# Two transformer layers with a routed expert between them: another layout of Q's parts, of the stacks and of the order of work

## The edit

The parts of Q are stored once instead of three times, and the load repeats them; K's load repeats its rows in one transfer instead of three. The key mask's row is loaded with each step's stack, and the stacks have room for six steps in turn instead of eight. There are nine places for bias tiles instead of six. The bias of the hidden layer comes into a column per chunk and is added by ScalarE, in place of a matmul with split biases. The centring of batch 1 moves from before the attention into its tables, expert and second-layer weights are loaded later, and all four tables are new.

```diff
-BIAS_HEADS = 6
+BIAS_HEADS = 9
+STACKS = 6
 PE_ORDER = (
-    "......sssssssTTTTsss..ssTTTTsssTTTTs",
-    "ssssTTTTsssTTTTsssCsCsTTTsTssCTTTTs",
-    "ssCsssFsTTTsCTTTTTsssCsCTTTTsssCssTTTT",
-    "sssTTTTsssFCssCTTTTsTsTTTsssCsCsTTTTs",
+    ".s.ssss..ssTTTs...ssTsTTTTssssTTsT",
+    "sTs..sTsTsTCCCsssTTsTCsssTsFTsTsTsTT",
+    "sTsTsTTssssTTsTCCCsssTTsTCsssTTFs",
+    "sTsTTTsTsTsTsTsTTsTssCCCsssTTsTCss",
 ...
 DVE_ORDER = (
-    "............................m.....m.m.mr.m.m.m.r.m.m.mmmrmmmrm",
+    ".....................m.mmmr.m..mm.r..m.....m.m.m.mr.m.m.m.mr..",
 ...
-                        if s == 0:
-                            sp.dma_start(scratch_q[b][l, p].rearrange("j r n -> r j n"),
-                                         qk_parts[:, p, 0:1, :].to_broadcast([P, PARTS, S])).then_inc(parts_out, 16)
-                        else:
-                            sp.dma_start(scratch_k[b][l, p], qk_parts[:, p, 1, :]).then_inc(parts_out, 16)
+                        scratch = (scratch_q, scratch_k)[s]
+                        sp.dma_start(scratch[b][l, p], qk_parts[:, p, s, :]).then_inc(parts_out, 16)
 ...
+                if step >= STACKS:
+                    sp.wait_ge(scores_ready, TILES * (step - STACKS + 1))
                 for p in range(PARTS):
                     rows = slice(p * PARTS * HD, (p + 1) * PARTS * HD)
-                    sp.dma_start(k_stack[rows, heads, :], src[:, h0:h0 + G, :]).then_inc(stacks_in[i], 16)
+                    src = scratch_q[b][l, p:p + 1].rearrange("i (d h) n -> i d h n", h=H)[:, :, h0:h0 + G, :]
+                    sp.dma_start(q_stack[rows, heads, :], src.to_broadcast([PARTS, HD, G, S])).then_inc(stacks_in[i], 16)
+                src = scratch_k[b][l:l + 1].rearrange("a j (d h) n -> a (j d) h n", h=H)[:, :, h0:h0 + G, :]
+                sp.dma_start(k_stack[0:KP, heads, :], src.to_broadcast([PARTS, PARTS * HD, G, S])).then_inc(stacks_in[i], 16)
+                sp.dma_start(k_stack[KP:KR, heads, :],
+                             key_mask[ROW * b:ROW * b + 1, :].unsqueeze(1).to_broadcast([1, G, S])).then_inc(stacks_in[i], 16)
 ...
+                for c in range(FC):
+                    sp.dma_start(b1[:, l, c:c + 1], a[f"{n}_cond_b1"][0:1, c * P:(c + 1) * P].rearrange("a p -> p a")).then_inc(b1_in, 16)
+            sp.wait_ge(scores_ready, IB * TILES)
             for b, e in enumerate(experts):
 ...
+                        nc.scalar.activation(hidden[:, c, :], bank_of(("hid", n)), ACT.Identity, scale=1.0,
+                                             bias=b1[:, k // B, c:c + 1]).then_inc(hid_based, 1)
-                        nc.scalar.activation(gate[:, c % 2, :], bank_of(("hid", n)), ACT.Tanh, scale=0.851).then_inc(gate_ready, 1)
+                        nc.scalar.activation(gate[:, c % 2, :], hidden[:, c, :], ACT.Tanh, scale=0.851).then_inc(gate_ready, 1)
 ...
-                nc.tensor.matmul(bank, hid_bias[:, l, c * P:(c + 1) * P], ones_bf[:, :], start=True, stop=False)
-                nc.tensor.matmul(bank, w1[:, l, c * P:(c + 1) * P], y[:, :], start=False, stop=True).then_inc(hid_ready, 1)
+                nc.tensor.matmul(bank, w1[:, l, c * P:(c + 1) * P], y[:, :], start=True, stop=True).then_inc(hid_ready, 1)
 ...
             def dense():
+                centre(1)
+                yield
                 variance(1)
 ...
             key_mask_sums()
-            centre(1)
             values(0)
 ...
-            pe.wait_ge(key_rows_in, 16 * (1 + B))
             with pe.If(by_query > 0):
```

More of the change, by code:

```diff
@@ L67 @@
 PE_ORDER = (
-    "......sssssssTTTTsss..ssTTTTsssTTTTs",
-    "ssssTTTTsssTTTTsssCsCsTTTsTssCTTTTs",
-    "ssCsssFsTTTsCTTTTTsssCsCTTTTsssCssTTTT",
-    "sssTTTTsssFCssCTTTTsTsTTTsssCsCsTTTTs",
[L72 to L83, removed]
+    ".s.ssss..ssTTTs...ssTsTTTTssssTTsT",
+    "sTs..sTsTsTCCCsssTTsTCsssTsFTsTsTsTT",
+    "sTsTsTTssssTTsTCCCsssTTsTCsssTTFs",
+    "sTsTTTsTsTsTsTsTTsTssCCCsssTTsTCss",
+    "sTTFssTTsTsTTsTsTTsTsTsTsTCCCCsssTFsTsT",
@@ new lines @@
+    "s.TsT.ssTsT.ssTT.ssTsTTs.TsTsTTC.....C...C....CsssT",
+    "sTTssTs....sssT.Fss.sTTTsT.sssTTT.sTsT.CC.",
+    "sssTTT...CCsssTTFTTsTsTTssTsTTTsTssTsTTCCCCsTTFTTTTTT",
+    "sssTTsTsTssTTTsTsCCCCsssTFssTTsTs.T",
+    "sTs.sTsT.sTss.TTsTsTsT.CCs.....s.sssT..C....s",
+    "ssTTTTsssss....C.Fss.sTTsT.ssTsTTT.ssT",
+    "s.sTTTs.sTCC...CsssTTTCTsTFssTsTTsTTsTssTTsTTTTCCCCTTFT",
+    "sssTTsTssTsTTsTsTsTsTTTssTsCCCCss",
+    "sTFsTsTTs.sTTs.sTsTsT.sTsT.sTsTsTsT.CCC.....s.",
+    "sssT.s.CssTFsTsTsTTsTsTTsTsTsTsTTTs",
@@ L84 @@
+    "sTsTCCCCsssTFsTsTTsTTsTsTsTTsTsTsTsTTsCCCTTTCTTFTTTTTTTTTTTTCCCCF.............",
 )
 DVE_ORDER = (
-    "............................m.....m.m.mr.m.m.m.r.m.m.mmmrmmmrm",
[L88 to L102, removed]
+    ".....................m.mmmr.m..mm.r..m.....m.m.m.mr.m.m.m.mr..",
+    "mmmmrmmmmrmmmmrnmmmmr",
+    "mmmmrmmmmrmmmmrmmmnrm",
+    "mmmmrmmmmrmmmmrmmmmr",
+    "mnmmmrmmmmrmmmrmmnmmmr",
+    "mm.mmrmm.m.mrmm.m.r.mm..........mmmr",
+    "mmmmr.mmmnr..mmmm.r.mmmm.r.m.",
+    "m.mm.r......mnmmmmrmmmmrmmmrmn",
+    "mmmmrmmmmrmmmmrnmmmmr",
@@ L103 @@
+    "m.mmmr.m.mmmrm.m..mr..m..mmm.r.....m",
+    "mmmmrmmmr.n.m.mmm.r.mmmm.r.m",
+    "mm.m.rm.......mmmmrnmmmmrmmmmrn",
+    "mmmmrmmmmrmmmmrmmmmrn",
+    "mmmmrmm.mmrm.m.mmrmm.m.r...m.",
+    "m.mm.rmmnmmmrmmmmrmmmmr",
+    "mmmmrnmmmmrmmmmrmmmmrnn...........",
 )
 ACT_ORDER = (
[L106 to L121, removed]
+    ".........hEEE..E..hEEEEhEEEEhEEEhE",
+    "EEhcEEEEhEEEEEEhhEEEhE",
+    "EEhcEEEEEEEEhEEEEEhhE",
+    "EEhcEEhEEEEEEEEEEEEhhc",
+    "EhEE.EEhEEh.EEEhEEEEEEh.........",
+    "EEEEhhcE.EEEEhEEE.EhEhEE",
@@ L122 @@
+    "E....cEEEEEEEEEEEEEEEhhhc",
+    "EEhEEEEEEEEEEEEEEhhc",
+    "EhEEE.EEhEE.hEEEEEEh........hE.E",
+    "EEEhhc.hEEEEEEE.hEEEEhEh....E",
+    "EEcEEhEEEEEEhEEEEEEhc",
+    "EEEEEEhEEEEEEEEEEhhc",
+    "EhEEE.EEhEEE.hEEEEhEE........hEc",
+    "EhEEEEEhEEEEEEEEEEhhc",
+    "EhEEEEEEhEEEEEhEEEhE",
+    "EEcEEEEEEEEEEEEEEc..........",
 )
 POOL_ORDER = (
-    "...pppppppp",
+    ".p.ppppppp",
     "pppppppp",
@@ L129 @@
     "pppppppp",
-    "ppppp.ppp",
-    "ppppp.ppp.",
+    "pppp.pppp",
+    "pppp.pppp.",
+    "pppppppp",
+    "pppppppp",
+    "ppp.ppppp",
+    "pppp.pppp.",
+    "pppppppp",
     "pppppppp",
     "pppppp.pp",
[L134 to L138, removed]
     "pppppppp",
@@ L188 @@
 BEFORE = [("scalars", 0), ("centre", norm("ada", 0)), ("variance", norm("ada", 0)), ("cond", 0),
-          ("spread", norm("ada", 0)), ("q", 0), ("k", 0), ("keys", 0), ("centre", norm("ada", 1)), ("v", 0)]
-DENSE = [("variance", norm("ada", 1)), ("spread", norm("ada", 1)), ("cond", 1), ("q", 1), ("k", 1), ("v", 1),
+          ("spread", norm("ada", 0)), ("q", 0), ("k", 0), ("keys", 0), ("v", 0)]
+DENSE = [("centre", norm("ada", 1)), ("variance", norm("ada", 1)), ("spread", norm("ada", 1)), ("cond", 1), ("q", 1), ("k", 1), ("v", 1),
          ("rot", 0), ("rot", 1)]
@@ L252, in build @@
         bv = sb("bv", [P, 2, D])
-        hid_split = sb("hid_split", [2, PARTS, F], BF16)
-        hid_bias = sb("hid_bias", [P, 2, F], BF16)
+        b1 = sb("b1", [P, 2, FC])
         minus_half = sb("minus_half", [P, QT])
@@ L276, in build @@
         v = sb("v", [P, NI, QT, G, VC])
-        q_stack = sb("q_stack", [KR, B * H, S], BF16)
-        k_stack = sb("k_stack", [KR, B * H, S], BF16)
+        q_stack = sb("q_stack", [KR, STACKS * G, S], BF16)
+        k_stack = sb("k_stack", [KR, STACKS * G, S], BF16)
+        key_mask = sb("key_mask", [2 * ROW, S], BF16)[:, :]
         bias = sb("bias", [P, BIAS_HEADS, QT, S])
@@ L288, in build @@
         wq, wk = (ctx_tok[:, 2 * n:2 * n + 2, :, :].rearrange("p l i n -> p l (i n)") for n in range(2))
-        ctx_t, y, centred, squares = (sb(n, [P, S]) for n in ("ctx_t", "y", "centred", "squares"))
+        ctx_t, y, centred = (sb(n, [P, S]) for n in ("ctx_t", "y", "centred"))
+        squares = ctx_t
         work = sb("work", [P, FC + 2, S])
@@ L293, in build @@
         qk_parts = work[:, 2:2 + PARTS, :].bitcast(BF16).rearrange("p i (s n) -> p i s n", s=2)
-        hid_row = ctx_raw[0:2, :]
         mask_u8 = probs[:, 0, 0:2, :].bitcast(U8).rearrange("p c (t s) -> p (c t) s", s=S)
-        key_mask = probs[0:2 * ROW, 3, 0, :].bitcast(BF16)[:, 0:S]
         key_rest = probs[0:2 * ROW, 3, 1, :]
@@ L301, in build @@
         ctx_acc = ctx.enter_context(nc.psum_tensor("ctx_acc", [P, S], F32))
-        scratch_q = [nc.dram_tensor(f"scratch_q{b}", (2, PARTS, PARTS, P, S), BF16, kind="Internal").ap() for b in range(B)]
+        scratch_q = [nc.dram_tensor(f"scratch_q{b}", (2, PARTS, P, S), BF16, kind="Internal").ap() for b in range(B)]
         scratch_k = [nc.dram_tensor(f"scratch_k{b}", (2, PARTS, P, S), BF16, kind="Internal").ap() for b in range(B)]
@@ L316, in build @@
         qkv_in = [sem(f"qkv_in{l}") for l in range(2)]
-        attn_w_in, ffn_w_in, expert_in = map(sem, ("attn_w_in", "ffn_w_in", "expert_in"))
```

(93 more changed lines are left out.)

## The computation

```python
def layer(src, src_mask, timestep, attention_bias, ...):       # L0 and L3
    emb = silu(sin_emb(timestep)) @ W_ada + b_ada
    scale, shift = split(emb)
    x = ln(src) * (1.0 + scale) + shift
    q, k, v = heads(x @ Wq + bq), heads(x @ Wk + bk), heads(x @ Wv + bv)
    scores = where(src_mask, -inf, q @ k.T / sqrt(8) + attention_bias)
    ctx = merge(softmax(scores) @ v)
    x = x + (ctx @ Wo + bo)
    h = ln(x) * g2 + beta2
    z = h @ W1 + b1
    return x + (z * sigmoid(1.702 * z)) @ W2 + b2

def expert(x, idx, ...):                                       # L1
    h = gelu(x @ Wi[idx] + bi[idx])
    return ln(h @ Wo[idx] + bo[idx] + x) * gamma[idx] + beta[idx]

x = layer(x, L0); x = expert(x); x = rotate_pairs(x, theta, phi); x = layer(x, L3)
```

## Baseline

| what | value |
|---|---|
| median of 3 runs | 407.3 us (402.71 to 407.74) |
| profiled execution | 402.47 us, span 400.7 us |
| busy of the span | TensorE 355.0 us (89%), VectorE 288.4 (72%), ScalarE 229.6 (57%), GpSimd 150.0 (37%) |
| granted clock, mean | 0.957 |

### Profiler output for the unedited kernel

How to read it: one execution, slowest core, us unless ns; L and a number is a source line. 1 busy time by engine, 2 the same in 40 slices (tenths; PEclk the granted TensorE clock), 3 DMA queues, 4 the chain that set the end, 5 groups by cost and what they waited for, 6 DMA issues and landing times.

```text
span 400.7 us, 6706 instructions
## 1 busy us (share of the span) xinstructions
PE 355.0 (89%) x2202; PEld 209.4 (52%) x2202; DVE 288.4 (72%) x1022; ACT 229.6 (57%) x396; POOL 150.0 (37%) x156
## 2 busy tenths in 40 slices
PE   4725689999999999999889999998999999999566
PEld 2314266565656655566546446665566545556132
DVE  2551799879798687599757774999888687895132
ACT  3410265867768653956737457767677664768201
POOL 2205245545454342264434322625546333452010
PEclk9985689999999999999999999999999999999959
DMA  5889999999999840366999631788999654700000
GB/s 164 324 268 240 222 292 303 288 303 336 381 379 308 303 186 1 119 226 235 317 270 244 247 105 62 267 311 280 276 300 334 255 204 164 279 7 0 0 0 28
DMA packets 27571, 88.39 MB, mean 221 GB/s; under 512 B 5064, under 2 KB 15886, under 8 KB 19344
## 3 DMA queue, kind: packets, MB, share of 16 engines
q10 hardware_dynamic: 8936, 61.08, 44.2%
q1 hardware_dynamic: 18600, 26.86, 23.1%
HBM read 81.04 MB, written 6.82 MB: 219 GB/s over the span
## 4 chain that ended last, share of the span: by engine, by line
PE 73%; issue 12%; DVE 6%; DMA 4%; ACT 2%; POOL 1%; SPq 0%; POOLq 0%; ACTq 0%; DVEq 0%
PE ring L843 25%; PE ctx_acc L854 13%; PE score L833 13%; PE ring L745 4%; PE ring L796 3%; PE ring L715 2%; PE ring L701 2%; PE ring L695 2%; DMA k_stack<-scratch_k 2%; PE ring L807 2%; PE ring L753 2%; PE ring L708 1%; PE ring L744 1%; DMA scratch_k<-work 1%; PE ring L862 1%
## 5 line engine op out<-in xcount | busy, mean ns | idle before, releaser
L539 POOL TENSOR_TENSOR bias<-row_max,bias 128x512 f32<-128x512 f32 x128 | 132.3, 1049 | 173.9 <-DVE row_max L1153 173.3
L1153 DVE CUSTOM_DVE_ANT_0 bias<-score,bias 128x512 f32<-128x512 f32 x256 | 166.4, 685 | 20.2 <-issue 18.6
L631 ACT ACTIVATE probs<-ring 128x512 f32<-128x512 f32 x256 | 135.2, 602 | 56.9 <-PE ring L843 54.3
L843 PEld LDWEIGHTS ring<-const,bias 128*128 128x128 f32 x1024 | 114.7, 143 | 35.7 <-issue 25.7
L843 PE MATMUL ring<-const,bias 128*128 128x128 f32 x1024 | 129.2, 276 | 4.2 <-ACT bias L623 3.7
L833 PE MATMUL score<-k_stack,q_stack 73*128 73x512 bf16 x256 | 79.1, 388 | 7.9 <-DVE row_max L1153 7.0
L854 PE MATMUL ctx_acc<-probs,v 128*9 128x512 f32 x512 | 65.6, 594 | 0.0
L623 ACT ACTIVATE bias<-bias,row_max 128x512 f32<-128x512 f32 x64 | 46.0, 721 | 28.0 <-DVE row_max L1153 27.9
L833 PEld LDWEIGHTS score<-k_stack,q_stack 73*128 73x128 bf16 x256 | 28.0, 115 | 51.4 <-DVE row_max L1153 42.9
L1160 DVE TENSOR_SCALAR bias<-bias,row_max 128x512 f32<-128x512 f32 x64 | 46.1, 720 | 0.9
L496 POOL TENSOR_TENSOR rstd<-rstd,minus_half 128x4 f32<-128x4 f32 x10 | 10.3, 1028 | 48.6 <-DVE rstd L961 48.5
(11 more groups left out here) (106 smaller groups left out, 243.3 us busy)
## 6 DMA issues: line engine op xcount, KB each, us to landing
bias<-in_bias_dram ACTq DMA_DIRECT2D x58, 1024.0 KB, 7.7
bias<-in_bias_dram SPq DMA_DIRECT2D x6, 1024.0 KB, 10.1
scratch_q<-work SPq DMA_DIRECT2D x12, 384.0 KB, 3.9
q_stack<-scratch_q SPq DMA_DIRECT2D x16, 288.0 KB
k_stack<-scratch_k SPq DMA_DIRECT2D x48, 96.0 KB
scratch_k<-work SPq DMA_DIRECT2D x12, 128.0 KB, 4.1
w<-in_L_cond_W_dram SPq DMA_DIRECT2D x4, 256.0 KB, 31.5
x<-in_x_t_dram SPq DMA_DIRECT2D x2, 256.0 KB, 2.9
```

Source lines behind the costliest of these rows:

```text
L539: nc.gpsimd.tensor_tensor(tile, top.to_broadcast([P, S]), tile, ALU.subtract).then_inc(shift_pool, 1)
L631: nc.scalar.activation(probs_of(step, j, c), bank_of(("turn", n)), ACT.Exp, scale=-1.0).then_inc(probs_ready, 1)
L843: mm = nc.tensor.transpose(bank[:, t * P:(t + 1) * P], bias[:, head % BIAS_HEADS, t, c * P:(c + 1) * P], ident)
L1153: nc.vector.tensor_tensor_reduce(bias[:, slot, t, :], score[:, m % BANKS, :], bias[:, slot, t, :], 1.0, LOWEST, ALU.add, ALU.max, row_max[ ...
```

## A guess before measuring

Start-up bounds first, TensorE from about 55 to 373 us, then the serial tail. Terms 4 + 6 + 3 + 1.5 = 14.5 us take 407.3 to about 393 us, 8 in 10 between 385 and 402 us.

## Measured

New time over old: 1.1168, so slower.

| | before | after |
|---|---|---|
| median | 407.52 us (4 runs, 402.71 to 408.74) | 454.04 us (4 runs, 451.93 to 455.56) |
| profiled execution | 402.47 us, span 400.7 | 451.93 us, span 448.9 |
| ratio to before | | 1.1168, 95% interval 1.1077 to 1.126 |
| TensorE busy | 355.0 us | 352.1 us |
| HBM written | 6.82 MB | 3.67 MB |

The account below looks back on a forecast made before the run.

Parts of the forecast that it names:

- Start-up: Before about 55 us: scores begin at 34 to 36 us instead of 43.55, 8 us earlier, counted as 4 us.
- VectorE would eat half of it: At start-up: VectorE inherits about 5 us of batch 1's work, so only 4 of the 8 us count.
- The bias matmuls: In TensorE's work: sixteen matmuls at 423 ns, 6.8 us busy, vanish; about 6 us with overlaps, some 1.5 in the tail.
- Order of the tables: On TensorE: context groups gathered in threes or fours, so roughly two switches per row of sixteen go: 3 us.
- Smaller stores of Q: At idle scores and the stall near 200 us, where the next block's stacks arrive late: 1 to 2 us back.
- The way to the other side: Two more score waits per row, 19 us, and no start-up gain: about 416 us; slower by over 2%: 0.06.
- the stretch that the forecast calls TensorE's: From about 55 to 373 us: TensorE bounds the kernel, busy 19.3 to 19.8 of every 20 us.

Follow-up runs that it names:

- run 83: Not a run's label but a count: by 117 us the changed kernel with both stack loads spread had run 83 score tiles; it measured 419.01 us.
- run 74: Not a run's label but a count: by 117 us the kernel before had run 74 score tiles; its median was 407.52 us.

## Looking back

### Why the prediction was wrong

The prediction was 393 us, faster; measured were 454.0 us against 407.5 us before, a ratio of 1.1168.

**The step that failed.** The prediction priced the new stores of Q, as 1 to 2 us given back by the next block's stacks arriving sooner, and put the new loads of the stacks at nothing, without a reason. They cost 35 to 45 us. TensorE's waits for stacks ahead of scores, 0.9 us before, grew to 30.2 us.

**The main cause.** Q's and K's stacks are now loaded by narrow transfers, that is, by ones that repeat by an outermost dimension of 3, and these move about three packets at a time instead of up to twelve and more. Put alone into the kernel before, with its old tables, bias places and stacks, the new store and these loads took it from 406.5 to 452.1 us. With nothing but the same loads written as transfers of 8 and 24 rows, the changed kernel went from 454.0 to 419.0 us (below: with the loads spread); with K's load alone rewritten it was 435.9 us, and K's store had not changed at all. The changed kernel with the key row loaded once instead of with each step took 448.7 us, so the row is not the cause. In the trace of the changed kernel the stacks' 4096-byte packets spend 187.4 us with one to three in flight (before: 40.9 us). That this is a count of engines follows from the rule in the Trainium skill, page "DMA: Bandwidth & Descriptors", section "Why a DMA increments its semaphore by 16 and not by 1" (the largest number up to 16 that divides both sides' slowest dimension); the trace gives no engine's name, but the three in flight agree with it.

**How it costs 46 us.** A step's 144 packets of 4096 bytes over three carriers (DMA engines) are 48 each; at the traced mean of 178 ns that is an estimate of 8.5 us. The first of the second layer's steps took 23.3 us from its first packet to its last, while bias tiles moved beside it, and the next one 7.8 us, nearly alone; before the change it was 6.1 and 7.9 us. By these numbers the three carriers share their time with bias tiles, which fits the bias tiles being held up in turn. The first scores of the second layer, of either batch, therefore came late (TensorE waited 13.5 us near 240 us, where the last transfer had been issued 24.6 us earlier, and 8.4 us near 335 us). A bias tile came late too: loaded by an issue that took 10.66 us, it landed 34.5 us after that issue began, and TensorE waited 13.2 us near 75 us; with the loads spread no score waited over 0.9 us for a row maximum. And the issuing queue stood still, up to 11.18 us on a 4 KB transfer between 91 and 146 us, so that Wo, the weights of the attention's output projection, queued behind the stacks, was issued at 146.0 us instead of 72.1 us, and TensorE waited 20.3 us for it; 15.1 us of this wait stayed with the loads spread, so the new order of work and of the queue has a part in it. The granted clock fell with the holes: 0.894 on average against 0.957.

**Start-up, 4 us forecast.** The step "scores start at 34 to 36 us instead of 43.6" nearly held: 36.36 us in the changed kernel, itself 5.2 us late for the stacks, and 30.66 us with the loads spread. That VectorE would eat half of it did not show: by 117 us the version with spread loads had run 83 score tiles where the kernel before had run 74, nine more, by estimate some 11 us at 20 us for 16 tiles; which part of the change gave that lead was not tried. But the forecast stopped at the start-up and did not follow the same queue to the second batch's stacks and to Wo. With the loads spread, TensorE was at Wo's matmul by 117.5 us and waited 15.1 us for the weights, which had been issued at 101.3 us behind the second batch's stacks: the lead was handed back. With the weights issued ahead of the second batch's stacks, 419.0 us became 410.7 us, and with the three megabytes for the new bias places also moved behind the stores, 401.4 us.

**The bias matmuls, 6 us forecast.** They are gone (6.8 us of rows), but TensorE's busy time fell only from 355.0 to 352.1 us, and in the profiled execution of the 401.4 us version it is 355.1 us, at a mean granted clock of 0.926 against 0.957. A lower clock can hide such a saving: the kernel before with nothing but the new store and loads has the same work for TensorE, and it was busy 366.0 us at a mean clock of 0.913. How much of the 6 us is left in the time was not tried.

**Order of the tables, 3 us forecast.** Not separated. Groups of context matmuls do run in threes and fours, and a score ahead of them costs 0.31 us.

**Smaller stores of Q, 1 to 2 us forecast.** HBM writes fell from 6.82 to 3.67 MB, but the waits for stacks, which this was to shorten, grew, because the loads on the other side of the same buffer had changed their shape. That shape was in the diff.

**The way to the other side** was named wrongly as well: finer tables were to add waits for row maxima, to about 416 us. With the loads spread those waits are 2.8 us, less than the 7.0 us before. And TensorE was not busy 19.3 to 19.8 of every 20 us throughout the stretch that the forecast calls TensorE's: from 200 to 220 us it was 18.04, behind the stacks of the second layer.

**What the rest of the change is worth.** With the loads spread and the two orders in the queue mended, everything else in the change together (tables, nine bias places, six stacks, the bias added by ScalarE, one copy of Q) gives 401.4 us, 0.9891 of before (0.984 to 0.9942): 1.1%, where 3.5% were forecast for the whole change. So the size of the forecast gain is not borne out either.

### What to carry to other kernels

For every transfer in a diff compare the outermost dimension of source and destination, not only bytes and count: repeating by a leading dimension of 3 made the same bytes 35 to 45 us dearer, and thirteen transfers per step, spread over 8 and 24 rows, beat five with the narrow form among them. When a profile names a small transfer as the one waited for, and its issue takes 12 us instead of 0.6, look at what fills the queue ahead of it. And when a stage starts earlier, follow the one queue that feeds it to the next thing that it must deliver, for a lead is kept only if weights and stacks move up too.

### What the runs showed of the hardware that was not expected

- A narrow transfer goes with slower ones beside it: packets of the bias tiles, a different queue, spent 44.7 us with one to three in flight (before 11.7, with the loads spread 15.2). And it is slowed itself, from 28.7 packets started in 2 us with few bias packets beside it to 10.6 with many.
- Issuing is not free of what is in flight: the 4 KB key row's issue took 0.64 us for the first step after the stores and 12.26 us for the next one, behind narrow loads. It is not only narrow loads that do this: in the kernel before, the issue of a Wo load took 13.83 us at 73.46 us. Eight loads of 512 bytes, 4 bytes to a partition, took 22.5 us to issue in the 401.4 us version.
- The issue of K's repeating load took 0.68 us at the least, twice the 0.36 us typical of one of plain rows.
- The mean granted clock fell with the holes: 0.957 before, 0.894 after, 0.918 with the loads spread.
